# Pair 0's keys and values inside the query stage, and three smaller moves, in a whole transformer layer

## The diff under test

Four things are moved. The matmuls and the copies of pair 0's 25 events are taken one per step into the query steps 7 to 31; the multiplication of the bound that needs all query maxima is split off (`bound_square`) and comes after the last step; pair 0's query load is issued in the last block; scores of pair 0 wait for one of three copies of rotated keys, no longer for all. The loads of 14 heads of attention output, two of 1792 KB, become fourteen of 256 KB, two ahead of the store of each of seven jobs, and the 16 loads of `wo` go out three at a time as jobs begin. The first feed-forward group (gate and up) goes ahead of the last `flip`. The last 1 MB store of the result is made in four. The first waits of the `wqa` loads are also put differently. Loops that only move are cut here.

```diff
@@ -373,6 +373,7 @@
         evicted = {"K": sKev, "V": sVev, "B": sB2}
         ev_index = {ev: n for n, ev in enumerate(events)}
         NPRE = NK + 1 + NV
+        EV0 = NJB * NP - NPRE
         aux_of = {ev: (n % 2 if n < NPRE else 1) for n, ev in enumerate(events)}
 
 
@@ -448,30 +449,6 @@
-            for j in range(NJB):
-                e.wait_ge(sQl[j % 2], 16 * (j // 2 + 1))
-                for P in range(NP):
...
@@ -501,11 +478,41 @@
+                e.wait_ge(sQl[j % 2], 16 * (j // 2 + 1))
+                for P in range(NP):
+                    g = j * NP + P
...
+                    if g >= 1:
+                        query_norm(g - 1)
+                    if g == 4:
+                        key_norms()
+                    if g == EV0:
+                        e.wait_ge(sWkvb, 16 * KVC)
+                    if g >= EV0:
+                        ev = events[g - EV0]
+                        for part in range(2 if ev[0] in "KV" else 1):
+                            side(ev, part)
+            query_norm(NJB * NP - 1)
+
+
             def scores(un):
                 u, P = un["u"], un["P"]
                 if un["u"] == 0 or pair_last[P - 1] + 1 == u:
                     e.wait_ge(sKev, NK * (P + 1))
-                    e.wait_ge(sKpF, 3)
+                    e.wait_ge(sKpF, 3 if P else 1)
@@ -545,10 +552,6 @@
                 e.matmul(aux[0][:, c:512], ones_b[:], padd[:, (u % PR) * 512 + c:(u % PR + 1) * 512],
                          start=un["first"], stop=un["last"]).then_inc(sSums, 1)
 
-            e.wait_ge(sWkvb, 16 * KVC)
-            for ev in events[:NPRE]:
-                for part in range(2 if ev[0] in "KV" else 1):
-                    side(ev, part)
             e.wait_ge(sQcp, NJB * NP)
             e.wait_ge(sQrope, NJB * NP)
             e.wait_ge(sQx, NJB * NP)
@@ -584,7 +587,7 @@
             for n in range(NTL):
                 q = n // 4
                 if n % 4 == 0:
-                    e.wait_ge(sAttL[q % 2], 32 * (q // 2 + 1))
+                    e.wait_ge(sAttL[q % 2], 16 * (H // 2 + 2 * (q // 2)))
                 for f in range(4):
                     g = 4 * n + f
                     if g >= 4:
@@ -597,9 +600,8 @@
                     mm.then_inc(sWoM, 1)
                     if f == 1 and n >= 1:
                         flip(n - 1)
-            flip(NTL - 1)
             e.wait_ge(sX2, 4 * NTL)
-            e.wait_ge(sTe, 2 * NTL)
+            e.wait_ge(sTe, 2 * (NTL - 4))
 
             for hf in range(2):
                 for sp in range(NSUP):
@@ -611,6 +613,9 @@
                             n = k * NSL + s
                             if hf and k == NUT:
                                 e.wait_ge(sXnL[s], 16)
+                            if n == 1:
+                                flip(NTL - 1)
+                                e.wait_ge(sTe, 2 * NTL)
                             if n >= 2:
                                 e.wait_ge(sSilu, n - 1)
                                 e.wait_ge(sGate, n - 1)
@@ -714,34 +719,6 @@
-            for j in range(NJB):
-                for P in range(NP):
-                    g = j * NP + P
...
@@ -771,10 +748,45 @@
                     e.wait_ge(sKp2, 1)
                     e.tensor_tensor(out=kb2[:, P % 2:P % 2 + 1], in0=a[:, 0:1], in1=kpm[:, 8:9],
                                     op=ALU.add).then_inc(sB2, 1)
-                    e.wait_ge(sB2, P + 1)
-                    e.wait_ge(sQx, NJB * NP)
-                    e.tensor_scalar(out=bnd[:, P * NJB:(P + 1) * NJB], in0=qm[:, P * NJB:(P + 1) * NJB],
-                                    scalar1=kb2[:, P % 2:P % 2 + 1], scalar2=None, op0=ALU.mult).then_inc(sB3, 1)
+                    if P:
+                        bound_square(P)
+
+            def bound_square(P):
+                e.wait_ge(sB2, P + 1)
+                e.wait_ge(sQx, NJB * NP)
+                e.tensor_scalar(out=bnd[:, P * NJB:(P + 1) * NJB], in0=qm[:, P * NJB:(P + 1) * NJB],
+                                scalar1=kb2[:, P % 2:P % 2 + 1], scalar2=None, op0=ALU.mult).then_inc(sB3, 1)
+
+            for j in range(NJB):
+                for P in range(NP):
+                    g = j * NP + P
...
+                    if g >= 1:
+                        query_max(g - 1)
+                    if g == 4:
+                        key_max()
+                    if g >= EV0:
+                        evict(events[g - EV0])
+            query_max(NJB * NP - 1)
+            bound_square(0)
+
 
             def bound(P):
                 e.wait_ge(sB4, 2 * P + 2)
@@ -807,8 +819,6 @@
                 e.tensor_tensor(out=astage[:, (T % 4) * 512:(T % 4 + 1) * 512], in0=bank[T % 2][:, 0:512],
                                 in1=rl[:, (T % 2) * 512:(T % 2 + 1) * 512], op=ALU.mult).then_inc(sO, 1)
 
-            for ev in events[:NPRE]:
-                evict(ev)
             bound(0)
             e.wait_ge(sQn, NJB * NP)
             e.wait_ge(sKpF, 1)
@@ -1008,6 +1018,14 @@
 
             for k in range(4):
                 e.wait_ge(sAst[k], 16 * (NJ // 4))
+            def gate_silu(n):
+                s = n % 2
+                e.wait_ge(sGmm, n + 1)
+                if n >= 2:
+                    e.wait_ge(sGate, n - 1)
+                e.activation(out=silu_t[:, s * 512:(s + 1) * 512], in_=psW[:, s * 512:(s + 1) * 512],
+                             func=AF.Silu).then_inc(sSilu, 1)
+
             for n in range(NTL):
                 if n >= 1:
                     unflip(n - 1)
@@ -1025,16 +1043,8 @@
                              bias=stC[:, 4 * n + 3:4 * n + 4]).then_inc(sXt, 1)
             unflip(NTL - 1)
 
-            for hf in range(2):
-                for sp in range(NSUP):
-                    for hc in range(SUPC):
-                        for s in range(NSL):
-                            n = (hf * NSUP + sp) * GG + hc * NSL + s
-                            e.wait_ge(sGmm, n + 1)
-                            if n >= 2:
-                                e.wait_ge(sGate, n - 1)
-                            e.activation(out=silu_t[:, s * 512:(s + 1) * 512], in_=psW[:, s * 512:(s + 1) * 512],
-                                         func=AF.Silu).then_inc(sSilu, 1)
+            for n in range(2 * NSUP * GG):
+                gate_silu(n)
             e.wait_ge(sEnd, 1)
 
 
@@ -1050,10 +1060,10 @@
             e.wait_ge(sXld[0], 32)
             key_weights(3)
             key_weights(4)
-            e.wait_ge(sXld[0], 48)
             for oc in range(QLC):
-                if oc == 2:
-                    e.wait_ge(sXld[1], 48)
+                if oc % 2 == 0:
+                    n = 6 + oc // 2
+                    e.wait_ge(sXld[n % 3], 16 * (n // 3 + 1))
                 e.dma_start(out=wqa_bf[:, oc * D:(oc + 1) * D], in_=wqa_d.ap()[oc]).then_inc(sWq[oc], 16)
             for lcx in range(QLC):
                 e.wait_ge(sProj, group_no[("q", 3, lcx)] + 1)
@@ -1079,6 +1089,8 @@
             e.wait_ge(sKev, NK * NP)
             e.wait_ge(sVev, NV * NP)
             for icx in range(ICC):
+                if icx % 3 == 0:
+                    e.wait_ge(sPV, jobs[NJ - 8 + icx // 3]["first"])
                 e.dma_start(out=wo_bf[:, icx * D:(icx + 1) * D],
                             in_=wo_d.ap()[icx * 128:(icx + 1) * 128, :]).then_inc(sWo, 16)
 
@@ -1131,6 +1143,21 @@
                     e.dma_start(out=q_a[P, 0][:, j * 512:(j + 1) * 512], in_=qst_a[:, r]).then_inc(sQsA[g % 3], 16)
                     e.wait_ge(sQrope, g + 1)
                     e.dma_start(out=q_a[P, 1][:, j * 512:(j + 1) * 512], in_=qst_b[:, r]).then_inc(sQsB[g % 3], 16)
+                    if j == NJB - 1 and P == 3:
+                        e.wait_ge(sProj, len(groups))
+                        for k in range(3):
+                            e.wait_ge(sQsA[k], 16 * len(range(k, g - 2, 3)))
+                            e.wait_ge(sQsB[k], 16 * len(range(k, g - 2, 3)))
+                        query_load(0)
+
+            def query_load(P):
+                if P >= 2:
+                    e.wait_ge(sS, pair_last[P - 2] + 1)
+                q = qslot[P % 2]
+                for p0, src, r0, rn, hh in ((0, 0, 0, 64, 0), (64, 1, 0, 32, 0), (96, 1, 64, 32, 0),
+                                            (64, 0, 64, 64, 1), (0, 1, 32, 32, 1), (32, 1, 96, 32, 1)):
+                    e.dma_start(out=q[p0:p0 + rn, hh * TOK:(hh + 1) * TOK],
+                                in_=q_a[P, src][r0:r0 + rn, :]).then_inc(sQh[P % 2], 16)
 
             for j in range(NJB):
                 if j >= 2:
@@ -1153,16 +1180,6 @@
-            query_load(0)
@@ -1180,8 +1197,10 @@
                     e.wait_ge(sPV, pair_last[NP - 2] + 1)
                     for k in range(4):
                         e.wait_ge(sAst[k], 16 * (NJ // 4 - 2))
-                    attention_load(0, 0, H - 2)
-                    attention_load(1, 0, H - 2)
+                if NJ - 8 <= T < NJ - 1:
+                    h = 2 * (T - NJ + 8)
```

(59 more changed lines are left out.)

## What the kernel has to compute

```python
x = x + attention(layernorm(x)); x = x + ffn(layernorm(x))     # x: 4 x 4096 x 2048, fp32
# attention, 16 heads of 64 + 64 (rope) columns:
q_latent = h @ Wqa                      # 2048 -> 1536
q = q_latent @ Wqb                      # -> 16 x 128, last 64 rotated
c_kv, k_pe = split(h @ Wkva)            # -> 512, 64 (k_pe rotated, shared by the heads)
k_nope, v = split(c_kv @ Wkvb)          # -> 16 x 64, 16 x 128
scores = q @ concat(k_nope, k_pe).T * 128 ** -0.5, causal; probs = softmax(scores)
out = (probs @ v) @ Wo
# ffn, hidden 8192:
gated = silu(x @ w_gate.T) * (x @ w_up.T); out = gated @ w_down.T
```

## Baseline

| | us |
|---|---|
| time, 3 runs: lowest, median, highest | 4391.71, 4847.33, 4926.44 |
| time of the profiled execution | 4393.78 |
| span of the profiled execution, slowest core (cores: 4374.2 to 4392.2) | 4392.2 |
| PE busy | 4223.6 (96%) |
| DVE busy | 1816.2 (41%) |
| ACT busy | 1072.9 (24%) |
| HBM read, written | 545.88 MB, 52.43 MB |

### One profiled run, no edit

One profiled execution on the slowest core, in us unless ns is written; L12 is line 12 of the kernel. 1 busy time (PEld: TensorE's weight loads), 2 busy tenths in 40 slices (PEclk: granted clock), 3 DMA queues, 4 the chain that ended last, 5 costly groups with the idle time before them and its releaser, 6 DMA issues.

```text
span 4392.2 us, 60703 instructions; the slowest of 8 cores (4374.2 to 4392.2 us)
## 1 busy us (share of the span) xinstructions
PE 4223.6 (96%) x20816; PEld 1984.1 (45%) x20816; DVE 1816.2 (41%) x3230; ACT 1072.9 (24%) x1362; POOL 202.5 (5%) x342
## 2 busy tenths in 40 slices
PE   5998989999999899999999999999999999999999
PEld 3444434444444444444444444444444444444444
DVE  4334566666665332242243243233243333233233
ACT  3332118888888422000000000000000000000000
POOL 0001100000000000000000000000000000000000
PEclk9999999999999999999999999999999999999999
DMA  9375210000003654435435435537634634534532
GB/s 215 107 147 131 82 43 20 21 20 21 22 21 69 191 180 73 82 58 90 83 58 87 87 58 84 90 58 182 125 68 87 115 68 84 98 58 72 102 58 96
DMA packets 109269, 374.43 MB, mean 85 GB/s; under 512 B 10416, under 2 KB 55600, under 8 KB 82352
## 3 DMA queue, kind: packets, MB, share of 16 engines
q0 software_dynamic: 43920, 227.82, 31.0%
q1 hardware_dynamic: 58144, 136.43, 9.7%
q10 hardware_dynamic: 6912, 6.29, 0.4%
HBM read 545.88 MB, written 52.43 MB: 136 GB/s over the span
## 4 chain that ended last, share of the span: by engine, by line
PE 87%; DVE 5%; issue 2%; ACT 2%; DMA 2%; SPq 0%; DVEq 0%; ACTq 0%; POOL 0%; POOLq 0%
PE psW L618 20%; PE psW L623 20%; PE bank L638 15%; PE psW L424 6%; PE psW L594 5%; PE stg L638 5%; PE psW L465 4%; PE psW L518 3%; PE bank L535 3%; PE stg L496 2%; ACT pring L976 2%; PE bank L545 1%; DMA attn_sc<-astage 1%; DMA xring<-x 1%; DVE kab L755 1%
## 5 line engine op out<-in xcount | busy, mean ns | idle before, releaser
L618 PE MATMUL psW<-xn,wgu 128*128 128x512 bf16 x4096 | 928.2, 380 | 1.5 <-ACT xn L1004 1.5
L623 PE MATMUL psW<-xn,wgu 128*128 128x512 bf16 x4096 | 925.8, 379 | 0.0
L867 DVE TENSOR_TENSOR gated<-silu,psW 128x512 bf16<-128x512 f32 x256 | 176.1, 688 | 1583.6 <-PE psW L623 1583.6
L1036 ACT ACTIVATE silu<-psW 128x512 f32<-128x512 f32 x256 | 152.9, 597 | 2464.1 <-PE psW L618 2464.1
L638 PE MATMUL bank<-wd_bf,gated 128*128 128x512 bf16 x3072 | 704.8, 379 | 0.0
L976 ACT ACTIVATE pring<-psW,bnd 128x1024 bf16<-128x1024 f32 (+3 forms) x640 | 610.1, 983 | 164.5 <-PE psW L518 115.8
L618 PEld LDWEIGHTS psW<-xn,wgu 128*128 128x128 bf16 x4096 | 401.4, 98 | 486.5 <-issue 5.0
L623 PEld LDWEIGHTS psW<-xn,wgu 128*128 128x128 bf16 x4096 | 400.7, 98 | 483.4
L891 DVE TENSOR_TENSOR x<-bank,x 128x512 f32<-128x512 f32 x744 | 513.1, 691 | 129.0 <-DVE x L891 109.1
L638 PEld LDWEIGHTS bank<-wd_bf,gated 128*128 128x128 bf16 x3072 | 300.6, 98 | 362.5
L535 PE MATMUL bank<-pring,vbuf 128*128 128x512 bf16 (+3 forms) x1280 | 341.6, 349 | 8.4 <-DVE astage L807 8.4
(11 more groups left out here) (112 smaller groups left out, 2468.3 us busy)
## 6 DMA issues: line engine op xcount, KB each, us to landing
wgu<-wgu POOLq DMA_DIRECT2D x128, 1024.0 KB, 31.5
wd_bf<-wdT POOLq DMA_DIRECT2D x128, 512.0 KB, 12.0
xring<-x SPq DMA_DIRECT2D x32, 1024.0 KB, 9.0
x<-x SPq DMA_DIRECT2D x16, 1024.0 KB, 9.2
y<-x SPq DMA_DIRECT2D x16, 1024.0 KB, 8.7
attn_sc<-astage SPq DMA_DIRECT2D x64, 128.0 KB, 1.8
wo_bf<-wo POOLq DMA_DIRECT2D x16, 512.0 KB, 31.1
x_sc<-x SPq DMA_DIRECT2D x8, 1024.0 KB, 5.2
```

Of the source, the lines that this page charges most:

```text
L618: mm = e.matmul(psW[:, s * 512:(s + 1) * 512], wgu[k % 8][:, dcx * 128:(dcx + 1) * 128], xn2[:, dcx * TH + s * 512: dcx * TH + (s + 1) * 512],
L623: mm = e.matmul(psW[:, (2 + s) * 512:(3 + s) * 512], wgu[k % 8][:, D + dcx * 128: D + (dcx + 1) * 128], xn2[:, dcx * TH + s * 512: dcx * T ...
```

## Timing with the edit

Change in run time: -0.7%.

| | before | after |
|---|---|---|
| times compared, us | 4391.3 to 4393.5 | 4359.8, 4362.8 |
| time of the profiled execution | 4393.78 | 4359.79 |
| span, slowest core (all cores) | 4392.2 (4374.2 to 4392.2) | 4357.9 (4350.4 to 4357.9) |
| PE busy | 4223.6 (96%) | 4215.2 (97%) |
| DVE busy | 1816.2 (41%) | 1814.2 (42%) |

The ratio is 0.993 with a 95% interval of 0.9913 to 0.9948, so 31 us less (23 to 38); runs in which a die was granted a lower clock are left out on both sides. Work and bytes are the same; what fell is the time in which TensorE stood or ran slowly.

A forecast was written before the change was run, and what follows sets the result against it. TensorE was taken to bound nearly the whole span, with gains only where it waits. Terms 15 + 11 + 7 + 2 = 35 us took 4391.7 to about 4357 us, between 4340 and 4384.

The forecast's parts named there:

- Pair 0: Between last query matmul and attention: moving its events into query steps saves 46 - 23 - 12, plus some 4: 15 us.
- The 4 us: At attention's start: first scores no longer held by the copies of rotated keys, some 4 us gained.
- the 23 us: In the query stage: TensorE pays about 23 us more for the moved event work, VectorE expected to fit.
- The rest left behind the last step: After the last query step: 5 us rotation and squares, about 7 us maximum, bound and first probabilities; 12 us together.
- The staging slot: In the last pair: small loads remove one job's 8.4 us wait for an output slot, plus clock loss: 11 us.
- The 3 us of clock: In the last pair, after the output slot wait: about 3 us of lowered clock that small loads should also remove.
- The feed-forward: At its start: a group placed there hides most of a 5.9 us tile wait and runs its first matmuls faster: 7 us.
- The last store in quarters: At the kernel's end: making the last store in quarters gives perhaps 2 us.
- the sum of 35 us: Whole kernel: forecast gains 15 + 11 + 7 + 2 us, taking 4391.7 to about 4357 us.
- The way to the other side: VectorE's 31 us stalls query steps, spread loads hold back stores, some 15 us new stalls: 4400 us; no separate chance given.

## Afterwards

### Why the prediction was right, and where a term was not

The forecast was 4357 us, between 4340 and 4384, no difference of 2%; measured were 4359.8 and 4362.8 us. The main cause of the measured gain of 31 us is pair 0's move: made alone it took 18.8 us off the stretch from the first query matmul to the first scores (236.7 to 217.9 us), and above all by its K events. A K event is four matmuls of TensorE that make 512 keys, and three reads of them by VectorE. Where these events stood alone, behind the query stage, VectorE paced them at 2.00 us each while TensorE's four matmuls took 1.02 at full clock; inside the query steps, of which TensorE fills all of the time and VectorE about two thirds, they cost TensorE's 0.87 only. With VectorE's part of each of the 8 K events made 0.46 us shorter, where it stood, the stretch lost 3.8 us. With just the K events and the bound's event moved it lost 16.1, of which 3.7 belong to the looser wait for the copies of rotated keys that this kernel had as well; the 16 V events (eight matmuls and one read each) gave 2.8.

- Pair 0 was put at 15 us: 46 us of stage, less 23 us more in the query steps, less 12 us left behind the last step, plus 4 us because the first scores no longer wait for the copies of rotated keys. Measured: 46.2 - 20.2 - 7.1 = 18.9. That VectorE would fit held. The 4 us held too: with the wait for all copies put back into the changed kernel the first scores came 3.7 us later. What was mis-sized is the cost: the 23 us came from 27.8 us of TensorE's busy time in 41 us. About 1 us of it is norm and score matmuls, and a group of matmuls that stands alone shows 1.02 or 1.03 us of busy time where one inside a query step takes 0.87, which over the groups that stood so is about 2 us more. Counting the matmuls is better: 23 K and V events lie before the last query matmul, and 23 x 0.87 = 20.0 us against 20.2 measured. By the Trainium skill, "TensorE: Matmul & The Clock Gate", Part 1, back-to-back matmuls of 512 columns start 215.7 ns apart at 2.4 GHz and 426.7 ns at 1.2 GHz; the trace agrees: the four of the first K event, at a granted clock of 0.53, took 1.72 us (430 ns each) where the stage stood alone, and sixteen gate matmuls at full clock take 3.45 us (215.6 ns each).
- The rest left behind the last step was put at 12 us less 4, so 8; it was 7.1. Bound and first probabilities come partly after the scores' start and so do not count in it. The short pause has a price of its own: TensorE's granted clock stayed low for longer behind the first scores (0.68 against 0.93 in the second 5 us), and attention took about 1 us more for it, a term that the sum did not have. Why the clock rose later was not tested.
- The staging slot (the last pair's wait for a free slot behind the large loads) was put at 11 us, 8.4 of wait and 3 of clock. On the core that was read, the slowest before, attention took 9.7 us less; but the mean over the cores is 4.7, since the wait was 1.9 to 8.4 us from core to core. The 3 us of clock had no row behind them: with the small loads alone attention took 5.8 us less on average, where the waits' mean was 4.8, so what came with the wait was 1 us. The mechanism is shown: small loads alone took the wait away on all cores, spreading the `wo` loads alone only on five, and those are the five on which no store behind the large loads took more than 8.0 us to issue (15.1 to 23.2 on the other three). This term was taken from the one worst core, and the slowest core after need not be that one.
- The feed-forward was put at 7 us, with a wait left for the copy after the last transposition: measured 7.2 (8.0 before the first gate matmul, 0.7 given back behind it). That it is due to the order of the first gate and up group and the last transposition was not run alone, but the trace shows it, and pair 0's move, the small loads and the spread `wo` loads do not do it: from the last matmul with `wo` to the first gate matmul took 9.5 to 9.7 us in each of the six kernels with the old order, whatever else was changed, and 1.5 to 1.6 us in the two with the new one. The two parts that never ran without the new order, the waits of the `wqa` loads and the last store, lie at the two ends of the kernel.
- The last store in quarters was put at 2 us and gave 0.0. This step failed. The last matmul starts 10.5 us before the end in both kernels. Quarters of 256 KB landed in 3.8 to 4.5 us (medians of the eight cores), stores of 1 MB in 3.9 to 4.2: here the landing did not shrink with the bytes. Whether a quarter by itself would land sooner, without the three and the 1 MB store issued within 4 us of it, stays open. The Trainium skill, "DMA: Bandwidth & Descriptors", section "Anatomy of one DMA", fits a transfer issued by GpSimd as 2.0 us plus the bytes over 436 GB/s; the estimate by it would be 4.4 us for 1 MB and 2.6 for 256 KB. For these stores, issued by SyncE, the first agrees and the second does not, and the measurement decides.
- That the sum of 35 us came so near to the 31 measured is in part luck: two misses were of opposite sign, 4 us too little for pair 0, 8 too much for slot and store together.
- The way to the other side, VectorE stalling the query steps and stores held back by the spread loads, did not come: no wait for VectorE's copies stands between the steps, and no slot wait is left.

### What to carry to other kernels

A short stage in which one engine makes the pace of small pieces is best put, piece by piece, into a stage in which that engine has room; the price is then the other engine's work at full clock, and it is counted by matmuls, not by busy time in a slow stretch. Mainly the pieces paced by the other engine bring much: 8 K events and the bound's gave about 12 us, the 16 V events 2.8. Large loads on a queue that also carries small stores with a ring behind them show up as a wait of the compute engine far away, differently on every core: read such a wait on all cores before it goes into a sum. Splitting the last store is worth something only where a smaller store lands sooner; here 256 KB landed as late as 1 MB.

### What was unexpected in the hardware

In the run with pair 0's move alone cores 6 and 7 spent 25.6 us more in the query stage than the other six. Core 6 and then core 3 by stretch:

```profile
core 6: us, PE busy (x) PEld busy (x) DVE busy (x) ACT busy (x) POOL busy (x), PEclk, DMA share, GB/s
480.00:500.00 20.00, 20.00 (x78) 8.28 (x77) 13.05 (x20) 3.25 (x6) 3.12 (x3) 0.81 0.23 74
```

```profile
core 3: us, PE busy (x) PEld busy (x) DVE busy (x) ACT busy (x) POOL busy (x), PEclk, DMA share, GB/s
480.00:500.00 20.00, 20.00 (x94) 9.10 (x93) 16.23 (x25) 3.81 (x8) 3.12 (x3) 1.00 0.12 41
```

Both are busy throughout, but core 6 gets 78 matmuls done and core 3 94, a ratio of 0.83 at a granted clock of 0.81. From 420 to 560 us core 6 had 0.81 in each stretch of 20 us but one, which had 0.71. In the run with `wo` spread alone the same came to cores 4 and 5 (a granted clock of 0.81, query matmuls 216 to 217 us against 190 to 191). The Trainium skill, "TensorE: Matmul & The Clock Gate", Part 1, tells of a limit of 13/16 (0.81) that a third core of a die doing dense matmuls brings on the whole die; here the level agrees, but the other two cores of the die, in the same stage, kept their 210.7 to 210.8 us, at a granted clock of 1.00 from 460 us on. So in both runs two cores of a die had the lower clock and two had not, and the measurement decides; what set it off is not shown.

One wait for the same slot, in one execution of one program on equal shapes, was 1.9 us on core 0 and 8.4 us on core 5. The spans of the cores lay 18.0 us apart before and 7.5 after, and the slowest span fell by 34.3 us where the mean fell by 30.3.
